# Shared expert multiplied from rows before layer norm, in a two-FFN mixture-of-experts kernel on one core

### Which function is being tuned?

```python
def _mlp(x, w_fc, w_proj):
    return jnp.square(jax.nn.relu(x @ w_fc.T)) @ w_proj.T
# FFN on flat = layernorm(x): T = 2048 rows, D = 128, E = 8 experts, d_ff = 512
logits = flat @ router_w.T
topk_p, topk_i = jax.lax.top_k(softmax(logits), 2)
for e in range(E):
    out = out + _mlp(flat, w_fc[e], w_proj[e]) * combine[:, e:e + 1]
out = out + _mlp(flat, shared_fc, shared_proj)          # the shared expert
# the whole:
x = x + 0.5 * _L0_ffn_ref(_layernorm(x), ...)           # FFN 1
x = x + _L0_attn_ref(_layernorm(x), ...)                # a recurrent block, not touched
x = x + 0.5 * _L0_ffn_ref(_layernorm(x), ...)           # FFN 2, same weights
```

### What does the change do?

The shared expert multiplies the raw transposed columns (`ln_t`, made for the router) with weights from which the column mean is subtracted once. TensorE sums the weights with a matrix of ones, ScalarE scales the sum, GpSimd adds it. The product is one float32 matmul for each chunk in place of three fp32r ones. The scale `0.5 * rs * rs` goes into the addition to the rows at the end, now four operations for each group. The transposes of normalised rows, the high and low parts and ten of TensorE's filler matmuls an FFN go. ScalarE squares the first seven chunks itself; its normalising of rows is spread between the chunks; the router's counts (`pe_counts`) stand behind the chunk named in `COUNT_AT`. The five words that hold the tiles' experts are read one a chunk. The fill of the slots with pads goes in pieces of three rows, and the shared projection's weights load ahead of it.

```diff
+ACT_SQUARES = 7
+ROWS_FIRST = (6, 2)
+COUNT_AT = (1, 3)
+PADS = 3
+            nc.vector.scalar_tensor_tensor(half_var[:], rs_y[:, 0:NBLK], 0.5, rs_y[:, 0:NBLK], ALU.mult, ALU.mult)\
+              .then_inc(scale_made, 1)
-        def pe_columns(pe, f):
...
-            pe_keep_busy(2 + f)
-            transposed(0)
-            transposed(1)
-            pe_keep_busy(1)
-            transposed(2)
+        def pe_counts(pe, f):
             pe.wait_ge(upto_done, f + 1)
             nc.tensor.matmul(bank[6][:, P:P + 2 * E], ones[:], upto[:, :, HALF - 1::HALF], start=True, stop=True)
...
-            transposed(3)
-            pe_keep_busy(5)
...
             def shared_fc(i):
-                pe.wait_ge(lnT_lo_done, g0 + g + 1)
+                pe.wait_ge(lnT_copied, 2 * f * NG + g + 1)
                 if f == 0 and i == 0:
-                    pe.wait_ge(w_lo_done, 1)
-                    pe.wait_ge(w_in[1], 16)
+                    pe.wait_ge(w_centred, 1)
                 if n0 + i >= 2:
                     pe.wait_ge(sq_done, n0 + i - 1)
-                nc.tensor.matmul(wide, w_hi, lnT_hi[:, cols], start=True, stop=False)
-                nc.tensor.matmul(wide, w_hi, lnT_lo[:, cols], start=False, stop=False)
-                nc.tensor.matmul(wide, w_lo, lnT_hi[:, cols], start=False, stop=True).then_inc(fc_done, 1)
+                nc.tensor.matmul(bank[i % 2][:], fc_w[:, 0, f_cols], ln_t[:, g * COLS:(g + 1) * COLS], start=True,
+                                 stop=True).then_inc(fc_done, 1)
...
+            for i in range(NS + 1):
                 if i < NS:
                     shared_fc(i)
+                if word_at(i) is not None:
+                    packed.append(expert_word(pe, f, word_at(i)))
+                if i == COUNT_AT[f]:
+                    pe_counts(pe, f)
+                if i:
+                    shared_project(i - 1)
+                if i >= FJ + 1 and (i - FJ - 1) % FJ == 0:
+                    shared_rows((i - FJ - 1) // FJ)
+            shared_rows(NG - 1)
+            pe_keep_busy(2)
+            transposed(0)
+            transposed(1)
+            for i in range(NS, NTILES + 1):
+                if i < NTILES:
                     fc(i)
...
+        def act_ffn(act, f):
+            act.wait_ge(rstd_done, f + 1)
+            for b in range(2):
+                act_normalised(b)
+            if f == 0:
+                act.wait_ge(w_summed, 1)
+                nc.scalar.activation(relu[:, 0, :], bank[7][:], ACT.Identity, scale=-1.0 / P).then_inc(w_mean_done, 1)
+                act_ratio(act, f)
+                for b in range(2, ROWS_FIRST[f]):
+                    act_normalised(b)
+                act_rows_again(act, f, 0)
             act_tiles(act, f)
...
+            def squared(i):
+                act.wait_ge(relu_done, n0 + i + 1)
+                if i >= 2 or f:
+                    act.wait_ge(proj_done, n0 + i - 1)
+                nc.scalar.activation(sq[:, i % 2, :], relu[:, i % 2, :], ACT.Square).then_inc(sq_done, 1)
...
                     rectified(i)
+                if i < ACT_SQUARES:
+                    squared(i)
+                if i == 1 and f == 1:
+                    act_ratio(act, f)
+                b = ROWS_FIRST[f] + i
+                if b < NBLK:
+                    act_normalised(b)
+                    if b % GRP == GRP - 1:
+                        act_rows_again(act, f, b // GRP)
...
             def fill(f):
-                sp.dma_start(slots_dram[f].ap().rearrange("(t p) c -> p t c", p=P),
-                             pad[:].unsqueeze(1).to_broadcast([P, NT, ROW])).then_inc(filled, 16)
+                sp.dma_start(slots_dram[f].ap().rearrange("(p n t) c -> p n (t c)", p=P, t=PADS),
+                             pad[:].rearrange("p t c -> p (t c)").unsqueeze(1)
+                             .to_broadcast([P, NT // PADS, PADS * ROW])).then_inc(filled, 16)
 
             sp.dma_start(fc_w[:, 0, :], experts[:, 0, 0, :]).then_inc(w_in[0], 16)
+            sp.dma_start(proj_w[:, 0, :], experts[:, 0, 1, :]).then_inc(w_in[1], 16)
             sp.wait_ge(consts_made, 2)
             fill(0)
-            sp.dma_start(proj_w[:, 0, :], experts[:, 0, 1, :]).then_inc(w_in[1], 16)
...
+            pool.wait_ge(w_mean_done, 1)
+            nc.gpsimd.tensor_tensor(fc_w[:, 0, :], fc_w[:, 0, :], relu[:, 0, :], ALU.add).then_inc(w_centred, 1)
             pool_tiles(0)
...
                 def add_shared(g):
                     dve.wait_ge(yrows_done, f * NG + g + 1)
-                    r = res[:].rearrange("p b d -> p (b d)")[:, g * COLS:(g + 1) * COLS]
-                    nc.vector.scalar_tensor_tensor(r, bank[2 + g % 2][:], 0.5, r, ALU.mult, ALU.add)\
-                      .then_inc(shared_added, 1)
+                    dve.wait_ge(ln_done, 2 * f * NBLK + (g + 1) * GRP)
+                    dve.wait_ge(scale_made, f + 1)
+                    for b in range(GRP):
+                        r = res[:, g * GRP + b, :]
+                        last = nc.vector.scalar_tensor_tensor(r, bank[2 + g % 2][:, b * P:(b + 1) * P],
+                                                              half_var[:, g * GRP + b:g * GRP + b + 1], r,
+                                                              ALU.mult, ALU.add)
+                    last.then_inc(shared_added, 1)
...
             route(dve, at, 0)
-            weights_low()
-            columns_low(0)
             tiles_of(0)
...
             pe_logits(pe, 0, 3)
-            pe_columns(pe, 0)
+            pe.wait_ge(w_in[0], 16)
+            nc.tensor.matmul(bank[7][:], ones[:], fc_w[:, 0, :], start=True, stop=True).then_inc(w_summed, 1)
+            pe_keep_busy(2)
             pe_tiles(pe, 0)
...
             pe_logits(pe, 1, 3)
-            pe_columns(pe, 1)
             pe_tiles(pe, 1)
```

More of the change, by code:

```diff
@@ L46 @@
 XLOADS = 2
-LN_BANK = (3, 4, 5, 7)
+ACT_SQUARES = 7
+ROWS_FIRST = (6, 2)
+COUNT_AT = (1, 3)
+PADS = 3
 TOL = 3e-5
@@ L152, in mk_macaron @@
         fc_w = sb("fc_w", [P, E + 1, F])
-        shared_parts = sb("shared_parts", [P, 2, F], F32R)
         tile_w = sb("tile_w", [P, 2, F])
@@ L158, in mk_macaron @@
         router_c = sb("router_c", [P, E])
+        half_var = sb("half_var", [P, NBLK])
         shift = sb("shift", [P, NBLK])
@@ L178, in mk_macaron @@
         digit = sb("digit", [1, NWORDS, PER_WORD])
-        pad = sb("pad", [P, ROW])
+        pad = sb("pad", [P, PADS, ROW])
         stats = sb("stats", [P, NBLK, 6])
@@ L212, in mk_macaron @@
         rounded = sb("rounded", [P, 2, T], F32R)
-        lnT_hi, lnT_lo = rounded[:, 0, :], rounded[:, 1, :]
         k_r = rounded[:, 0, :]
@@ L275, in mk_macaron @@
         ln_copied = sem("ln_copied")
-        lnT_hi_done = sem("lnT_hi_done")
-        lnT_lo_done = sem("lnT_lo_done")
+        scale_made = sem("scale_made")
+        w_summed = sem("w_summed")
+        w_mean_done = sem("w_mean_done")
+        w_centred = sem("w_centred")
         upto_done = sem("upto_done")
@@ L300, in mk_macaron @@
         proj_in = sem("proj_in")
-        w_hi_done = sem("w_hi_done")
-        w_lo_done = sem("w_lo_done")
         outT_copied = sem("outT_copied")
@@ L595, in pe_columns, with expert_word, word_at, expert_of @@
               .then_inc(counted, 1)
-            transposed(3)
-            pe_keep_busy(5)
-        def tile_experts(eng, f):
+        def expert_word(eng, f, n):
             eng.wait_ge(words_done, f + 1)
-            packed = [eng.value_load(words[0:1, n:n + 1], min_val=0, max_val=(1 << 24) - 1) for n in range(NWORDS)]
-            return [bass.ds(((packed[t // PER_WORD] >> (3 * (t % PER_WORD))) & 7) + 1, 1) for t in range(NT)]
+            return eng.value_load(words[0:1, n:n + 1], min_val=0, max_val=(1 << 24) - 1)
+        def word_at(i):
+            return i - NS // 2 if NS // 2 <= i < NS // 2 + NWORDS else None
+        def expert_of(packed, t):
+            return bass.ds(((packed[t // PER_WORD] >> (3 * (t % PER_WORD))) & 7) + 1, 1)
         def tile_q(i):
@@ L632, in shared_fc @@
                 g, f_cols = i // FJ, slice(i % FJ * P, (i % FJ + 1) * P)
-                pe.wait_ge(lnT_lo_done, g0 + g + 1)
+                pe.wait_ge(lnT_copied, 2 * f * NG + g + 1)
                 if f == 0 and i == 0:
-                    pe.wait_ge(w_lo_done, 1)
-                    pe.wait_ge(w_in[1], 16)
+                    pe.wait_ge(w_centred, 1)
                 if n0 + i >= 2:
                     pe.wait_ge(sq_done, n0 + i - 1)
-                wide, cols = bank[i % 2][:], slice(g * COLS, (g + 1) * COLS)
-                w_hi, w_lo = (shared_parts[:, n, f_cols] for n in range(2))
-                nc.tensor.matmul(wide, w_hi, lnT_hi[:, cols], start=True, stop=False)
-                nc.tensor.matmul(wide, w_hi, lnT_lo[:, cols], start=False, stop=False)
-                nc.tensor.matmul(wide, w_lo, lnT_hi[:, cols], start=False, stop=True).then_inc(fc_done, 1)
```

(56 more changed lines are left out.)

### What did one profiled run look like?

How to read it: one execution, slowest core, us unless ns; L and a number is a source line. 1 busy time by engine, 2 the same in 40 slices (tenths; PEclk the granted TensorE clock), 3 DMA queues, 4 the chain that set the end, 5 groups by cost and what they waited for, 6 DMA issues and landing times.

```text
span 545.6 us, 10911 instructions
## 1 busy us (share of the span) xinstructions
PE 478.1 (88%) x3251; PEld 399.0 (73%) x3251; DVE 331.3 (61%) x1249; ACT 257.0 (47%) x693; POOL 246.2 (45%) x366
## 2 busy tenths in 40 slices
PE   7878999999469889999999999998897899999960
PEld 6444699999325688888888888885563459999950
DVE  4853555555285577777788787774676345554523
ACT  3642455555303455555555555553563345555530
POOL 3077745445301325555544555545007774444440
PEclk8888999999869999999999999999977999999985
DMA  9983161100267000000000000000001316010008
GB/s 191 210 297 93 56 176 34 34 29 30 65 166 120 1 2 2 2 1 1 4 0 2 1 2 1 2 2 0 2 2 44 97 50 182 31 34 30 27 19 227
DMA packets 41207, 30.96 MB, mean 57 GB/s; under 512 B 3870, under 2 KB 36773, under 8 KB 41152
## 3 DMA queue, kind: packets, MB, share of 16 engines
q1 hardware_dynamic: 31296, 19.17, 15.3%
q0 software_dynamic: 4544, 8.47, 4.7%
q10 hardware_dynamic: 5312, 2.62, 1.8%
HBM read 15.55 MB, written 15.61 MB: 57 GB/s over the span
## 4 chain that ended last, share of the span: by engine, by line
PE 68%; DVE 13%; ACT 7%; issue 4%; DMA 3%; POOL 3%; DVEq 1%; ACTq 0%; POOLq 0%
PE bank L1117 14%; PE bank L692 14%; PE bank L679 12%; PE bank L650 5%; PE bank L553 5%; DMA stage<-y_dram 2%; PE bank L1011 2%; ACT ahead_a L1063 2%; PE bank L572 2%; PE bank L667 2%; POOL sq L1112 1%; ACT sq L1064 1%; DVE sq L1093 1%; PE bank L641 1%; PE bank L1013 1%
## 5 line engine op out<-in xcount | busy, mean ns | idle before, releaser
L1466 DVE TENSOR_TENSOR sq<-bank,relu 128x512 f32<-128x512 f32 x110 | 76.0, 691 | 111.6 <-ACT relu L783 105.7
L1238 POOL DMA_INDIRECT y_dram<-y_out,stage x78 | 75.7, 971 | 80.0 <-ACT y_out L800 77.5
L783 ACT ACTIVATE relu<-bank 128x512 f32<-128x512 f32 x110 | 65.7, 597 | 86.8 <-PE bank L643 49.9
L1233 POOL DMA_INDIRECT slots_dram<-rows,slots x64 | 63.0, 985 | 69.2 <-DVE slots L491 50.3
L692 PE MATMUL bank<-proj_w,sq 128*128 x624 | 86.3, 281 | 3.0 <-DVE sq L1466 2.9
L679 PE MATMUL bank<-tileT,tile_w 128*128 128x128 f32 x624 | 82.1, 275 | 0.0
L692 PEld LDWEIGHTS bank<-proj_w,sq 128*128 128x128 f32 x624 | 75.6, 191 | 6.8 <-issue 4.1
L679 PEld LDWEIGHTS bank<-tileT,tile_w 128*128 128x128 f32 x624 | 75.9, 192 | 1.0 <-issue 1.0
L553 PE MATMUL bank<-ones 128*128 128x512 f32 x60 | 36.0, 750 | 15.0 <-DVE res L1501 12.5
L800 ACT ACTIVATE y_out<-bank,stage 128x128 f32<-128x128 f32 x78 | 28.7, 368 | 34.5 <-PE bank L692 30.7
L650 PE MATMUL bank<-sq,proj_w 128*128 128x512 f32 x64 | 37.4, 669 | 1.6 <-DVE sq L1466 1.5
(11 more groups left out here) (282 smaller groups left out, 1226.2 us busy)
## 6 DMA issues: line engine op xcount, KB each, us to landing
slots_dram<-pad SPq DMA_DIRECT2D x2, 2535.0 KB, 17.4
stage<-slots_dram SPq DMA_DIRECT2D x18, 260.0 KB, 4.7
fc_w<-experts SPq DMA_DIRECT2D x1, 2048.0 KB, 15.1
proj_w<-experts SPq DMA_DIRECT2D x1, 2048.0 KB, 21.2
stage<-y_dram SPq DMA_DIRECT2D x8, 256.0 KB, 5.5
stage<-y_dram ACTq DMA_DIRECT2D x8, 256.0 KB, 6.1
y_dram<-y_out,stage POOLq DMA_INDIRECT x78, 2.2
res<-x SPq DMA_DIRECT2D x4, 256.0 KB, 3.8
```

What stands on the lines that cost most here:

```text
L783: nc.scalar.activation(relu[:, i % 2, :], bank[i % 2][:], ACT.Relu).then_inc(relu_done, 1)
L1233: nc.gpsimd.indirect_dma_start(to, bass.IndirectOffsetOnAxis(slots[:, n:n + 1], 0), rows[:, k, b, :], None, bounds_check=limit, oob_is_err ...
L1238: nc.gpsimd.indirect_dma_start(y_dram.ap(), bass.IndirectOffsetOnAxis(tiles[:, t, P:P + 1].bitcast(U32), 0), y_out[:, t % YBUFS, :], None, ...
L1466: nc.vector.tensor_tensor(sq[:, i % 2, :], bank[i % 2][:], relu[:, i % 2, :], ALU.mult)\
```

### How fast was the old version?

| | before |
|---|---|
| median of 3 runs (lowest to highest) | 551.27 us (548.2 to 551.75) |
| the profiled execution: its time, its span | 547.39 us, 545.6 us |
| busy PE / DVE / ACT / POOL, share of the span | 88% / 61% / 47% / 45% |
| chain that ended last: PE / DVE / ACT / issue / DMA | 68% / 13% / 7% / 4% / 3% |
| granted TensorE clock, mean; 397.0 to 413.9 us; 462.8 to 526.0 us | 0.947; 0.80; 1.00 |
| load of tiles, `stage<-slots_dram`, 260 KB each, median to landing | 4.7 us |
| `slots_dram<-pad`, 2535 KB, median to landing | 17.4 us |

### What happened to the run time?

The edit saved 2.3% of the run time.

| | before | after |
|---|---|---|
| median (lowest to highest) of 10 executions each | 551.51 us (543.72 to 555.86) | 534.56 us (533.17 to 536.06) |
| ratio, 95% interval | | 0.9768 (0.9721 to 0.9816) |
| the profiled execution: its time, its span | 547.39, 545.6 us | 534.72, 533.0 us |
| mean granted clock of the profiled execution | 0.947 | 0.953 |
| tiles of group 3 transposed, FFN 1 and FFN 2 | 78.16, 462.80 us | 71.67, 448.61 us |

The kernel is faster by about 2.3% (1.8 to 2.8%). The ratio leaves out four executions of the kernel before in a slower state (552.81 to 555.86 us): without them its mean is 547.2 us, and the gain is 12.7 us, where the medians of all executions lie 17 us apart. The two profiled spans differ by 12.6 us and the two fastest executions by 10.6 us.

The account below looks back on a forecast made before the run. Tile group 3's load behind the last scatter bounds the kernel; gains of 3 to 5 us in FFN 1 and 5 to 7.5 in FFN 2, less 4.5, gave 4 to 8, 7.5 taken: 543.8 us, range 538.5 to 549.

Parts of the forecast that it names:

- The limit that the prediction named: Tile group 3 waits for the last scatter and its load: near 73 to 75 us in FFN 1, 455 to 458 in FFN 2.
- The low clock behind the wait: TensorE after its wait of about 5 us for group 3: low clock for about 4 us, losing 2 us per FFN.
- later counts: Counts behind the first chunks in FFN 1 may push routing and scatters back by half a microsecond.
- The routing in FFN 2: Routing, slots and 32 scatters run at the pace they had, so group 3's load is issued at 452.5 us.
- FFN 2 behind the routing: Tile group 3 in FFN 2 reached near 455 to 458 us, a gain of 5 to 7.5 us, less 2 for the clock.
- The rival that did not come: Counts 8 us late in each FFN behind chunks ScalarE releases late: about 559 us; slower by over 1% given 0.08.

### Why was the prediction right in kind and too small in size?

**The main cause.** Before, TensorE could not start the shared expert until VectorE had finished the routing, and the 16 chunks then pushed the expert tiles past the moment when their data was there. After the change the chunks run while VectorE routes and GpSimd scatters. With the shared expert put back behind the routing, and the counts and the normalising of rows ahead of it again, the kernel took 544.46 us instead of 534.56: 9.9 us of the gain of 12.7 us. The rest of the gain, about 3 us, is not separated by a run. What makes the overlap possible is that ScalarE squares the first seven chunks: with the squares on VectorE alone it took 545.36 us, since VectorE is routing until about 29 us in FFN 1 and TensorE stood still for 8.41 us.

**The limit that the prediction named held.** It said that most of the 12 to 18 us of earlier end of the shared stage would be lost again, because the late tiles wait for the last of 32 scatters and a load. TensorE did come early and wait there, 4.42 us in FFN 1 and 5.88 us in FFN 2, and went on at 71.67 and 448.61 us. Work added to TensorE ahead of that wait (6.9 us of filler matmuls) cost 0.6 us. The first scatters held back by a wait of 10.4 us in all, with no work added anywhere, cost 12.7 us. Both together show that scatters and load, not TensorE's work, set that moment.

**The low clock behind the wait held.** It was put at an estimated 2 us in each FFN. The transposes, the next two sets of eight passes and a part of a third took 1.11 + 1.71 + 1.71 + 0.99 us in FFN 1, where 0.44 + 3 x 0.89 us is usual: 2.4 us lost. In FFN 2 about 1.4 us were lost (group 3 came 14.2 us earlier than before, the last result of a tile 12.7). The granted clock of the stretch in FFN 1 was 0.50, the lower of the engine's two levels (1.2 GHz of 2.4), after a wait of 4.42 us for a DMA; this is the row of 70 to 75 us in the changed kernel's table of stretches (us, PE busy, granted clock, DMA share, GB/s):

```profile
70.00:75.00 5.00, 3.33 (x16) 0.50 1.06 300
```

The Trainium skill, in "TensorE: Matmul & The Clock Gate", section "HAM oscillation — how this bites in real kernels", tells of a kernel that waits for a DMA between bursts of matmuls and starts each burst at the low clock; the trace agrees, with 1.71 us in place of 0.89.

**What was mis-sized.** The prediction was 543.8 us, a gain of 7.5 us. The measured median lies 9.2 us below it and 3.9 us under the range of 538.5 to 549; by the ratio the gain is 12.7 us, at the far edge of the range. What came out too small rests on one assumption, that the routing, the scatters and the load of group 3 keep the times of the trace before: the load of FFN 1 was issued 1.3 us sooner than that, and the routing of FFN 2 took 2.1 us less. Between the two profiled executions 12.6 us fall into these steps:

- FFN 1, predicted 3 to 5 us less 0.5 for later counts and 2 for the clock, so 0.5 to 2.5 us. Group 3 came 6.5 us earlier (78.16 to 71.67), and the last result of a tile 4.3 us earlier (143.01 to 138.74). The first scatter did come 0.4 us later (25.81 to 26.24). But the load of group 3 was issued at 68.8 us, where 70.1 of the trace before had been carried over; and of a range of 2.8 to 5.2 us to landing, the head of the queue took 2.8. Before, the load had been issued 4 us after the last scatter's start (66.09 to 70.1), against 2.3 us now (66.50 to 68.82) and 2.3 us in FFN 2 of the same trace before (450.18 to 452.48). Why it was 4 us that once stays open. It is not the fill of the slots: with that in pieces of one row again it was 2.4 us (66.47 to 68.85), and the kernel took 534.09 us.
- Between the FFNs another 0.9 us: the layer norm's end in FFN 2 (the start of VectorE's operation that writes `shift`) went from 396.95 to 391.81 us, 5.1 us earlier in all. A part of it is the filler ahead of the recurrent block, 11.37 us before and 10.64 after.
- The routing in FFN 2, predicted at "the pace they had": from the shift to the first scatter it took 13.5 us before (396.95 to 410.46) and 11.4 after (391.81 to 403.21), 2.1 us less, and as the scatters now set the end, all of this counts. VectorE's first operation behind the counts, before and then after:

```profile
405.75 0.42 DVE L465 TENSOR_TENSOR reached<-bank,fill_steps 128x256 f32<-128x256 f32 x1 [2.19 <-PE bank L594]
```

```profile
398.50 0.42 DVE L467 TENSOR_TENSOR reached<-bank,fill_steps 128x256 f32<-128x256 f32 x1 [0.48 <-PE bank L587]
```

VectorE idled 2.19 us for the counts before and 0.48 us after. The counts had stood behind filler matmuls and transposes in TensorE's order before, but the new order is not what shortened the wait. In the table of stretches (columns as above) TensorE ran at a granted clock of 0.51 just there before, and at 1.00 after; before, then after:

```profile
396.00:400.00 4.00, 4.00 (x12) 0.51 0.00 0
400.00:404.00 4.00, 4.00 (x13) 0.64 0.02 6
```

```profile
396.00:400.00 4.00, 4.00 (x15) 1.00 0.00 0
400.00:404.00 4.00, 4.00 (x14) 1.00 0.00 0
```

With four more filler matmuls behind the shared expert, and the counts in the new order, TensorE happened to run at 0.51 and 0.64 in that stretch too: VectorE then waited 2.32 us, and the routing took 13.9 us. With the first scatters held back the clock was low there as well, and the wait 2.21 us; with the fill in pieces of one row it was 1.00, and the wait 0.47 us. So these 2.1 us go with the clock. The prediction could not have read them from the order of the work, and that the change itself keeps the clock up there is not shown: as far as these traces go, this part of the gain is chance.

- FFN 2 behind the routing, predicted 5 to 7.5 us less 2: group 3 came another 6.9 us earlier, of which the clock took back 1.4 by the last result of a tile. This term held.

**The rival that did not come.** The prediction feared counts 8 us late behind chunks that ScalarE releases late, and 559 us. In FFN 1 VectorE waited 0.4 us longer for the counts (0.37 to 0.77 us), and in FFN 2 no longer than before. They stand behind the first product of the second and of the fourth chunk, and ScalarE's squares of the chunks ahead of them were not late: TensorE stood still there for 0.58 us at the most.

**The pads in larger pieces gave nothing.** The fill of FFN 1 took 16.5 us, and 19.2 us in pieces of one row with the rest of the change in place; both end before the first scatter at 26.2 us, and the kernel took 534.56 and 534.09 us.

### What carries over to other kernels?

When a stage is moved ahead of another engine's serial work, first find what the stage behind it also waits for: here a chain of 32 scatters and a load capped the gain at the slack between a landing and its use, and a delay put on that chain then counted in full. Do not carry the times of that chain over from one trace as if they were fixed: here the same routing took 11.4 or 13.9 us with TensorE's clock, and the issue of the load 2.3 or 4 us behind the last scatter. A gain in such a step is the change's own only if other traces of the same order of work show it too. An overlap needs every step of the moved stage on an engine that is free: an early product alone gave nothing, while its squares still stood behind the routing.

### What did the runs show of the hardware?

A fill of 128 x 4096 float32 elements on GpSimd, 3.51 us long, held up a cast of 128 x 16 elements on VectorE until it ended: 2.76 us, where the same cast takes 0.17 in the changed kernel, while a reduction beside the same fill ran in its usual 0.29 us. The Trainium skill, in "SBUF — State Buffer", section "SBUF: two separate sides", says that VectorE in its two-port modes and GpSimd take turns on one pair of ports, each for a whole instruction. The trace agrees with that for the cast. The same section says that VectorE's own pair of ports waits for nobody, and the trace agrees with that for the reduction; which pair either operation used, and so that the ports are the cause, is not shown by any row here.
